# The order of stores and refills on one DMA queue, and where the adjacency pieces lie in a body

## What was changed

The second step's pieces are dealt out as three, three, two and none instead of two at each of the four places. In both steps the first half's stores go onto the queue first, then the refills but for those that belong to the last place of the body before, then the second half's stores, then the remaining refills, then the loads.

```diff
@@ places(n, b), n = 1
-            if b <= 0:
+            if b < 0:
                 return (0, 4, 2, 2)
+            if b == 0:
+                return (0, 4, 2, 0)
             if b < NT - 4:
-                return (2, 2, 2, 2)
+                return (3, 3, 2, 0)
             if b == NT - 4:
-                return (2, 2, 0, 0)
+                return (3, 3, 0, 0)
             return (0, 0, 0, 0)
@@ the Sync queue's body(n, b)
-                pieces(first_piece[n, b] + RING)
                 if tile(b - 1):
                     store_turned(G - 1, 0)
+                    pieces(first_piece[n, b] + RING - places(n, b - 1)[3])
                     store_turned(G - 1, 1)
+                    pieces(first_piece[n, b] + RING)
                     load_turned(G - 1, 0)
                     load_turned(G - 1, 1)
+                pieces(first_piece[n, b] + RING)
```

## The computation

```python
h = relu(layernorm(x))                 # x: 4096 x 256, adj: 4096 x 4096
R = adj + eye; R = R / R.sum(-1, keepdims=True)
Xf = Xa = h; Z = 0
for n in range(2):                     # the two steps
    q = Xa @ W1.T @ W2.T; k = Xa @ W3.T
    probs = softmax(q @ k.T)           # 4096 x 4096
    # keep the largest entries of each row up to a mass of 0.9, renormalise
    A = top_p(probs, 0.9)
    Xf = R @ Xf                        # adjacency
    Xa = A @ Xa                        # attention
    Z = Z + Xf @ U1[n].T + Xa @ U2[n].T
out = x + layernorm(h + Z) * ln_g + ln_b
```

## The kernel as it stood

| | before |
|---|---|
| median time | 2942.4 us |
| profiled execution, its own time | 2939.09 us |
| profiled span | 2937.3 us |
| TensorE matmul busy | 2404.6 us (82%) |
| VectorE busy | 2141.2 us (73%) |
| ScalarE busy | 1847.0 us (63%) |
| GpSimd busy | 1067.6 us (36%) |
| mean granted TensorE clock | 0.909 |
| idle of TensorE ahead of attention (waits for AT from DRAM) | 392.0 us |

### Profiler output for the unedited kernel

One profiled execution on the slowest core, in us unless ns is written; L12 is line 12 of the kernel. 1 busy time (PEld: TensorE's weight loads), 2 busy tenths in 40 slices (PEclk: granted clock), 3 DMA queues, 4 the chain that ended last, 5 costly groups with the idle time before them and its releaser, 6 DMA issues.

```text
span 2937.3 us, 37561 instructions
## 1 busy us (share of the span) xinstructions
PE 2404.6 (82%) x10308; PEld 2028.3 (69%) x10308; DVE 2141.2 (73%) x5462; ACT 1847.0 (63%) x1331; POOL 1067.6 (36%) x2952
## 2 busy tenths in 40 slices
PE   5689999999999999998795788788587788878744
PEld 3577778777877787777674677667476677667633
DVE  5387777877777778877627777787877777777884
ACT  3776776677667766776148666656466666666640
POOL 0232222222222222223004545545455545555552
PEclk9889999999999999999897898899789898989877
DMA  4255665566556755676663655655456755665444
GB/s 154 67 140 149 177 171 156 157 178 174 156 153 178 182 153 159 168 186 163 158 209 108 180 148 150 177 150 154 130 143 171 184 148 149 174 183 149 122 111 120
DMA packets 692720, 458.06 MB, mean 156 GB/s; under 512 B 554656, under 2 KB 609504, under 8 KB 676000
## 3 DMA queue, kind: packets, MB, share of 16 engines
q1 hardware_dynamic: 692384, 454.64, 58.2%
HBM read 297.24 MB, written 157.29 MB: 155 GB/s over the span
## 4 chain that ended last, share of the span: by engine, by line
issue 41%; PE 23%; POOLq 11%; SPq 9%; DMA 6%; DVE 6%; POOL 3%; DVEq 2%
PE psA L614 15%; POOLq L447 11%; SPq L351 7%; PE psR L595 6%; DMA AT<-t_s 5%; SPq L362 2%; DVEq L799 2%; DVE cand L899 1%; DVE M L892 1%; PE psL L574 1%; PE psL L575 1%; DVE E L976 1%; POOL thr L481 1%; POOL frac L457 1%; POOL frac L462 1%
## 5 line engine op out<-in xcount | busy, mean ns | idle before, releaser
L614 PE MATMUL psA<-XA,AT 128*128 128x256 f32 x4096 | 1037.0, 417 | 392.0 <-DMA AT<-t_s 392.0
L614 PEld LDWEIGHTS psA<-XA,AT 128*128 128x128 f32 x4096 | 881.4, 217 | 541.0 <-DMA AT<-t_s 417.5
L715 ACT ACTIVATE sink<-E,thr 128x4096 uint8<-128x4096 f32 x192 | 712.1, 3709 | 258.4 <-DVE thr L877 162.6
L722 ACT ACTIVATE sink<-E,thr 128x4096 uint8<-128x4096 f32 x192 | 712.2, 3709 | 15.0 <-issue 0.4
L892 DVE SCALAR_TENSOR_TENSOR M<-E,thr 128x2048 f32<-128x2048 f32 x130 | 305.4, 2350 | 236.8 <-POOL thr L485 151.9
L1100 DVE TENSOR_SCALAR_CACHE_REDUCE E<-psL 128x1024 f32<-128x1024 f32 x256 | 308.9, 1220 | 215.2 <-PE psL L575 207.3
L595 PE MATMUL psR<-XA,adj 128*128 128x257 f32 x2048 | 459.4, 381 | 0.0
L595 PE MATMUL psR<-XB,adj 128*128 128x256 f32 x2048 | 455.4, 381 | 2.2 <-DMA adj<-adj_dram 2.2
L595 PEld LDWEIGHTS psR<-XA,adj 128*128 128x128 f32 x2048 | 390.5, 191 | 59.8
L595 PEld LDWEIGHTS psR<-XB,adj 128*128 128x128 f32 x2048 | 391.4, 191 | 57.7 <-DMA adj<-adj_dram 2.6
L468 POOL TENSOR_TENSOR walk<-power 128x2 f32<-128x2 f32 x192 | 72.6, 378 | 899.5 <-ACT power L730 899.5
(11 more groups left out here) (159 smaller groups left out, 2231.7 us busy)
## 6 DMA issues: line engine op xcount, KB each, us to landing
adj<-adj_dram SPq DMA_DIRECT2D x512, 256.0 KB, 3.2
t_s<-M SPq DMA_DIRECT2D x512, 256.0 KB, 3.9
AT<-t_s SPq DMA_DIRECT2D x512, 256.0 KB, 6.0
qt<-q_s SPq DMA_DIRECT2D x64, 128.0 KB, 8.9
XB<-x_dram SPq DMA_DIRECT2D x4, 1024.0 KB, 9.4
z_s<-z_t SPq DMA_DIRECT2D x32, 128.0 KB, 8.8
q_s<-kq_t SPq DMA_DIRECT2D x32, 128.0 KB, 8.4
v_s<-v_t SPq DMA_DIRECT2D x32, 128.0 KB, 8.3
```

The lines of the kernel that those rows point to most:

```text
L614: last = nc.tensor.matmul(psA[:, 0:D], lhs[:, h, j // 2, j % 2], XA[:, jt, 0:D], start=(jt == 0), stop=(jt == NT - 1))
L715: nc.scalar.activation(sink[:], E[G % 3][:], ACT.Relu, bias=thr[p], scale=-1.0, accum_out=rsum[p])
L722: nc.scalar.activation(sink[:], E[G % 3][:], ACT.Sign, bias=thr[p], scale=-1.0, accum_out=ssum[p]).then_inc(sums_ready[role], 1)
```

## On the chip

New time over old: 0.9428, so faster.

The changed kernel takes 2778.5 us (median of 4 runs, 2774.15 to 2782.62) against 2947.5 us before in the same comparison: a ratio of 0.9428 with a 95% interval of 0.9397 to 0.9459, so 5.7% faster. The profiled spans are 2774.4 and 2937.3 us. What follows on steps and bodies is read from one profiled execution of each kernel, and single executions of the kernel before lie between 2927.6 and 2953.0 us, so a difference of some 10 us between two such readings says nothing.

What follows compares the result with a forecast made beforehand. TensorE, waiting for its late operand through DRAM, was taken to set the pace. Savings of 5 us a body in the second step and 2.6 in the first, 31 times 7.6, 235 us, took 2942 to about 2707; predicted 2710, range 2630 to 2820.

Steps and rivals of the forecast that it cites:

- The cause, and the bound in the second step: Second step: four refills queued ahead of the turned tile's stores keep TensorE waiting for its operand, 7.7 us a body.
- What comes next: VectorE: Second step: VectorE is next at about 37.2 us a body, 44.4 less 7.2 of waits, so 5 us is taken.
- The second step's term: Second step: 5 us saved a body, not 9, counted 31 times.
- The first step's term: First step: 2.6 us saved a body, counted 31 times, as GpSimd's threshold holds VectorE for 4.3 us.
- The slow matmuls behind a wait: Attention on TensorE: 32 matmuls take 8.88 us after the wait, 7.09 in the second half; part of 1.8 us returns.
- The case against: refills that come too late: Both steps: refills behind a turn and four stores starve TensorE, 8 us lost against 6 saved, about 3060 us; slower 0.04.

## Review

### Why the direction was right and the gain came out smaller

**The cause, and the bound in the second step: right.** The argument was that the queue, by waiting for four adjacency pieces to be used before it stored a tile that VectorE had long turned, held back the round trip through DRAM on which TensorE's attention waits. That is the main cause of the measured 5.7% (2947.5 to 2778.5 us). In the second step, in one body of each kernel, the loads of the turned tile began 17.6 us after the turn before the change and 10.4 us after it with the change; TensorE's wait fell from 7.7 to 2.7 us a body, and the step took 1159.5 us instead of 1289.2 (from its first to its last exponential on ScalarE). With the new order on the queue alone the kernel took 2836.6 us and saved 73.7 us in the second step; with the new placement of the pieces alone it took 2853.4 us and saved 94.8 us there. Both parts are needed for the full gain, and they overlap: 168.5 us in sum, 129.7 together. The whole kernel saved 169 us, where the sum behind the forecast of 2710 us had 235.

**What comes next: VectorE, right, but TensorE shares its loop.** The forecast stopped at about 37 us a body, where VectorE would have no wait left. Measured: 36 to 37 us in most bodies, with 2.0 us a body left of VectorE's waits for TensorE. Some 1.35 us more work on VectorE in each body of the second step cost 38 to 47 us after the change and 13 us before it. The trace shows the loop that now closes once a body: VectorE ends the turn at 2210.67 us and takes the two logits chunks, TensorE's next logits wait for that (0.27 us, twice), six adjacency pieces follow (10.53 us), and VectorE waits for the last of them:

```profile
2208.35 2.32 DVE L1097 STREAM_TRANSPOSE M<-E 128x2048 f32<-128x2048 f32 x1
...
2212.43 0.50 PE L578 MATMUL psL<-K,qt 128*128 128x512 f32 x1 [0.27 <-DVE E L1104]
...
2214.93 10.53 PE L599 MATMUL psR<-XB,adj 128*128 128x256 f32 x48
...
2225.49 0.48 DVE L1173 SCALAR_TENSOR_TENSOR zf<-psR,rs,zf 128x256 f32<-128x256 f32 x1 [0.95 <-PE psR L599]
```

This wait, 1.6 us a body, was not foreseen. It is the price of moving six pieces ahead of attention: with two places of two pieces there (the order alone changed) it does not appear. So TensorE's logits and six pieces are part of the same loop as VectorE's work; no run changed their length alone.

**The second step's term: the saving a body right, the number of bodies wrong.** The sum took 5 us in each of 31 bodies, 155 us. Over the last 27 bodies the saving is 129.2 us (from 1627.83 to 2791.90 before, from 1594.63 to 2629.55 after), 4.8 a body. The four start-up bodies took 26.7, 28.1, 32.5 and 37.9 us before and 26.7, 28.1, 32.5 and 37.3 after: a pipeline that is still filling has hardly a wait to give back. That error is about 25 us. The body of 44.4 us in the forecast was 1200 us over 27 waits; by the exponentials' starts it is 43.1 on average, which less VectorE's 7.2 us of waits is 35.9.

**The first step's term: this step failed.** The sum took 2.6 us a body there, 31 times, about 80 us; the step saved 32.6. The reason given for stopping at 2.6 was GpSimd's threshold, for which VectorE waits. With the threshold computed earlier that wait fell from 110.7 to 10.1 us and the kernel still took 2781.5 us, since ScalarE's exponential and copies, later in the same in-order chain, ended at the same distance from attention. What holds the first step is a loop over two bodies of the changed kernel, and so bodies of 36.9 and about 44.5 us alternate. In it, from the end of one attention by ScalarE's chain and VectorE's selection and turn to the stores it is 42.8 us (937.4 to 980.2), the round trip through DRAM is 20.5, and the next but one attention itself 18.8, 82 in all, 41 a body. The change left the loads behind all stores and refills but the last four in this loop. Before it, the round trip was 23.8 us: the turn below ended at 789.26 and attention began at 813.03.

```profile
786.95 2.31 DVE L1093 STREAM_TRANSPOSE M<-E 128x2048 f32<-128x2048 f32 x1
```

So it got only 3.3 us shorter, which in a loop over two bodies is some 1.6 us a body by estimate; measured are 1.2 (41.8 to 40.6 us), where the sum had 2.6. With the loads of the first half moved ahead of the last two refills the kernel took 2715.7 us, 62.9 less, with 38.5 us on average and no alternation in the bodies of the first step, and that shows that the round trip is a link of the loop. That this is close to the forecast of 2710 us is luck: the first step then saves 100 us instead of the 80 of the sum, which makes up for most of what the second step lacks.

**The slow matmuls behind a wait: right in kind, not in when it comes back.** I counted on part of 1.8 us a body from matmuls that run slowly just after TensorE has waited. The rows show it as the granted clock: 32 matmuls took 7.10 us at 1.00 behind no wait, the upper level of 2.4 GHz throughout, and 10.16 us at 0.70 behind a wait of 4.21 us, a mean between that level and the lower one of 1.2 GHz. The Trainium skill, page "TensorE: Matmul & The Clock Gate", section "HAM oscillation — how this bites in real kernels", describes this pattern, waits for data that let the clock fall so that each tile starts cold; by that rule the trace agrees, with 0.70 against 1.00. But in the first step the long bodies still had waits of 3.1 to 5.9 us, so the slow start stayed in about every second body: from 200 to 1400 us it is in 13 groups of 32 matmuls, at 9.4 us on average, where before the change it was in 24, at 9.0. In the second step 11 of 28 groups got back to 7.20 us, all behind waits of 2.25 us or less, where before none did. With the loads moved ahead, the waits of 27 groups in that stretch were 0.5 to 2.2 us and 26 of them took 7.20 us. That is why 2.7 us off the round trip bought some 4 us of a two-body loop.

**The case against: refills that come too late.** It did not happen. In the first step TensorE waited 8.0 us in all for adjacency pieces, in the second 1.7, although their median time from issue to landing rose from 3.2 to 8.6 us: the ring of six has that much in hand.

### What to carry to other kernels

On an in-order queue put the transfer that closes the longest loop first, and let refills that have a ring in hand wait; read where the queue stands when its operand is ready. Before adding up waits, follow the loop that contains them, over two bodies if engines work on different tiles: bodies of alternating length are its sign, and a wait inside a chain of in-order waits (here the threshold) may cost nothing when removed. Price only the bodies in which the wait exists, and look for matmuls slowed by a wait, as shortening the wait pays for them too, but only once it is short.

### What was unexpected in the hardware's behaviour

The matmuls' slow start does not grow smoothly with the wait. In the traces of the kernel before, the changed one and the four made by changing the order alone, the placement alone, the first loads or the threshold, 32 matmuls took 7.20 us behind every wait of 0.15 to 1.85 us. Behind waits of 1.86 to 3.62 us some groups took 7.20 us and others 8.6 to 10.2, and behind longer ones all took 8.6 to 10.2. Within that the wait's length decides nothing: 10.24 us stands behind 2.86 (978.88, before the change) and 8.57 behind 8.41 (2385.14). The runs don't show what does. And two refills issued between two groups of stores cost the queue 2.00 us in the changed kernel (983.55, when TensorE had been done with those pieces since 981.67), where two behind the first loads took 0.90 us (945.67, with those loads moved ahead) and four behind all loads 1.85 (2255.84, before the change). The runs don't show why.
